# Lag sums on eight cores: direct blocks by DMA and VectorE, border pieces by their diagonals, statistics sooner

### What does this kernel compute?

```python
# layer 0
n = groupnorm(x, 32)
q, k, v = split(depthwise3x3(conv1x1(n, qkv_w), qkv_dw_w))      # 96 channels each
q, k = q / norm(q), k / norm(k)                                 # over all pixels, per channel
attn = softmax(einsum("bhcn,bhdn->bhcd", q, k) * 16 ** -0.5)    # 6 heads of 16 channels
x = x + conv1x1(einsum("bhcd,bhdn->bhcn", attn, v), proj_w)
# layer 1
n = groupnorm(x, 32)
w = (sigmoid(batchnorm(mean(n) @ w1.T)) @ w2.T + b2)            # 3x3 per sample and channel
x = x + depthwise3x3(n, w) + bias
```

### What was edited?

It does several things at once.

- The direct blocks of the lag sums are no longer selected by matmuls. Eight DMAs move them from `acc_sb` to partitions 0 to 95 (`parts`), VectorE adds the high and low halves, and adds each sum to the mirrored blocks while it reads those from PSUM. The third sum (`direct2`) needs no move. All six banks are copied by ScalarE.
- Of the border pieces, the k-by-q product alone is made in place of the two products of 96x192, and the diagonals of q and k come from ScalarE (squares), GpSimd (a running sum) and two matmuls with ones. Four border pieces stand ahead of the selections, one behind them, five behind the products of the lags.
- The statistics are taken every 2.9 blocks instead of 3.5, and what hangs on them begins 14 blocks sooner. The pairs of v run over blocks 91 to 490 instead of 105 to 510, and the last unit's taps and the bottom row's move from behind the loop into it.
- The sums over 13 lags are made by additions in halves instead of one strided reduction.
- SyncE's loads behind the loop stand in another order.

```diff
-STATS_STEP = 3.5
-EARLY = 94
-V_FIRST = 105
+STATS_STEP = 2.9
+EARLY = 80
+V_FIRST = 91
+V_END = 490
...
-V_STEP = (BLOCKS - 2 - V_FIRST) / (NU * UP)
+V_STEP = (V_END - V_FIRST) / (NU * UP)
+BOTTOM_AT = V_END + 10
...
-    return [n for n, (u, t) in enumerate(TAP_OF[:taps_done(LATE)])
-            if V_FIRST + int((u * UP + UP - 1) * V_STEP + 1 + (t - 1) * V_STEP * UP / FUSED) == block]
+    return [n for n, (u, t) in enumerate(TAP_OF)
+            if (V_FIRST + int((u * UP + UP - 1) * V_STEP + 1 + (t - 1) * V_STEP * UP / FUSED) if u < LATE else
+                V_END + 1 + t if u == LATE else BOTTOM_AT + 2 + t // 2) == block]
...
-RING_EARLY = 7
+RING_FIRST = 4
+RING_EARLY = 5
+ROW_PIECES = 6
...
+            sp.wait_ge(v_made, NU * UP)
+            first_x(0)
+            sp.wait_ge(coef_stored, 16)
+            sp.wait_ge(row_summed, BH)
+            sp.dma_start(selections[:, :], const[:, LATE_CONST:STATS_CONST]).then_inc(selections_loaded, 16)
+            sp.wait_ge(act_did, at(ACT_STEPS, "acc5"))
+            for kind, dx, load, slot, chunk, n in PARTS:
+                sp.dma_start(parts[kind][chunk * CHUNK:(chunk + n) * CHUNK, dx, :],
+                             acc_sb[slot * CHUNK:(slot + n) * CHUNK, load, :]).then_inc(parts_moved, 16)
+            sp.dma_start(lag_coef[:, :, :], coef_dram).then_inc(coef_loaded, 16)
+            sp.wait_ge(v_tap, taps_done(NU + 1))
+            first_x(1)
             for u in range(V_RING):
                 load_unit(u)
-            sp.wait_ge(v_made, NU * UP)
-            first_x(0)
+            sp.wait_ge(v_late_stored, 32)
+            first_x(2)
...
-                for half in range(2):
-                    ins = nc.tensor.matmul(bank(0)[0:C, half * QK:(half + 1) * QK],
-                                           ring_sb[0:n, j % 2, half * C:(half + 1) * C], ring_sb[0:n, j % 2, 0:QK],
-                                           start=(j == 0 and half == 0), stop=(j == len(EDGES) - 1),
-                                           skip_group_check=True)
-                ins = nc.tensor.matmul(bank(0)[0:C, 2 * QK:2 * QK + C], ring_sb[0:n, j % 2, QK:3 * C],
+                nc.tensor.matmul(bank(0)[0:C, 0:C], ring_sb[0:n, j % 2, C:QK], ring_sb[0:n, j % 2, 0:C],
+                                 start=(j == 0), stop=(j == len(EDGES) - 1), skip_group_check=True)
+                ins = nc.tensor.matmul(bank(0)[0:C, C:QK], ring_sb[0:n, j % 2, QK:3 * C],
                                        ring_sb[0:n, j % 2, QK:3 * C], start=False, stop=(j == len(EDGES) - 1),
                                        skip_group_check=True)
...
             pe.wait_ge(selections_loaded, 16)
-            dve("acc5")
-            act("acc4")
+            act("acc5")
             for dx in range(3):
...
-                for i, (a, k) in enumerate(DIRECT):
-                    if a == dx:
-                        nc.tensor.matmul(o[:, 0:len(dys) * C], const_("direct", 128)[:, i * C:(i + 1) * C],
-                                         acc_sb[:, k, (dys[0] + 2) * C:LAGN], start=first, stop=False,
-                                         skip_group_check=True)
-                        first = False
...
-            for k in (1, 3, 5):
-                step(nc.vector.tensor_copy(acc_sb[:, k, :], bank(k)[:, 0:LAGN]))
-
-            for n in range(taps_done(LATE), taps_done(NU + 1)):
-                tap(n)
...
+            dve.wait_ge(act_did, at(ACT_STEPS, "acc5"))
+            step(nc.vector.tensor_tensor(direct2[:, :], acc_sb[0:C, 0, :], acc_sb[0:C, 2, :], ALU.add))
+            dve.wait_ge(parts_moved, len(PARTS) * 16)
+            step(nc.vector.tensor_tensor(parts["H"][:, 1, :], parts["H"][:, 1, :], parts["L"][:, 1, :], ALU.add))
+            step(nc.vector.tensor_tensor(parts["H"][:, 0, :], parts["H"][:, 0, :], parts["L"][:, 0, :], ALU.add))
+            for dx, direct, first, d in ((0, parts["H"][:, 0, 2 * C:LAGN], 0, 3), (1, parts["H"][:, 1, :], 3, 5),
+                                         (2, direct2[:, :], 8, 5)):
+                pe(f"lags{dx}")
+                after(f"direct{dx}")
+                step(nc.vector.tensor_tensor(lags[0:C, first:first + d, 0:C],
+                                             bank(1 + dx)[0:C, 0:d * C].rearrange("p (d c) -> p d c", c=C),
+                                             direct.rearrange("p (d c) -> p d c", c=C), ALU.add))
...
-            step(nc.vector.reduce_sum(dots[:, :], dots_all[:, :, :].rearrange("p d a -> p a d"), AX))
+            sum_lags(dots_all, dots, "dots")
...
+            for k in (0, 2, 4):
+                take_sums(k)
+            ring_piece(0)
+            for k in (1, 3):
+                take_sums(k)
+            ring_piece(1)
+            take_sums(5)
```

More of the change, by code:

```diff
@@ L65, in held @@
             if name[0] in kinds and int(name.split()[1]) == dx]
-DIRECT = [(dx, k) for dx in range(3) for k in range(NLOADS) if held(k, dx, "HL")]
+PARTS = [("H", 1, 0, 3, 0, 1), ("H", 1, 1, 0, 1, 2), ("H", 0, 1, 2, 0, 2), ("H", 0, 5, 3, 2, 1),
+         ("L", 1, 2, 3, 0, 1), ("L", 1, 3, 0, 1, 2), ("L", 0, 3, 2, 0, 2), ("L", 0, 4, 0, 2, 1)]
+for _kind, _dx, _load, _slot, _chunk, _n in PARTS:
+    for _i in range(_n):
+        assert LOADS[_load][2][_slot + _i] == f"{_kind}{_chunk + _i} {_dx}"
 MIRROR = [(dx, k) for dx in range(3) for k in range(NLOADS) if held(k, -dx, "L")]
@@ L247 @@
 for _name, _n in (("ident", 128), ("avg_sum", C), ("off_head", C),
-                  ("counts", NL), ("ones", 128), ("near", MC), ("direct", len(DIRECT) * C), ("mirror", len(MIRROR) * C),
+                  ("counts", NL), ("ones", 128), ("near", MC), ("mirror", len(MIRROR) * C),
                   ("group_means", STATS_SETS * C), ("channel_sums", STATS_SETS * C)):
@@ L252 @@
 NCONST = _at
-LATE_CONST = CONSTS["direct"][0]
+LATE_CONST = CONSTS["mirror"][0]
 STATS_CONST = CONSTS["group_means"][0]
@@ L276, in constants @@
     part("near")[:, 0:128] = abs(p[:, None] // 2 - p[None] // 2) <= 1
-    for name, pairs, sign, kinds in (("direct", DIRECT, 1, "HL"), ("mirror", MIRROR, -1, "L")):
+    for name, pairs, sign, kinds in (("mirror", MIRROR, -1, "L"),):
         for i, (dx, k) in enumerate(pairs):
@@ L300 @@
 PE_STEPS = (["means0", "folded", "folded_v", "sums_turned"]
-            + [f"ring{j}" for j in range(RING_EARLY)] + [f"lags{dx}" for dx in range(3)]
+            + [f"ring{j}" for j in range(RING_FIRST)] + [f"lags{dx}" for dx in range(3)]
+            + [f"ring{j}" for j in range(RING_FIRST, RING_EARLY)]
             + [f"lag_w{j}" for j in range(7)] + [f"lag_qk{d}" for d in range(NL)]
-            + [f"ring{j}" for j in range(RING_EARLY, len(EDGES))] + ["ring_qk"]
-            + [f"lag_v{k}" for k in range(3)] + ["dots_t", "lags_turned", "dots_v0", "dots_v1", "logits", "dots_v2", "v_x"]
+            + [f"ring{j}" for j in range(RING_EARLY, len(EDGES))] + ["ring_dots"]
+            + [f"lag_v{k}" for k in range(3)] + ["ring_squares", "dots_t", "lags_turned", "dots_v0", "dots_v1", "logits", "dots_v2", "v_x"]
             + ["attn_proj", "x1_total", "mean_row", "v_quad", "x1_squares", "means1", "hidden", "dynamic",
@@ L310 @@
               "counts", "rect_rows_turned"]
-             + ["acc1", "acc3", "acc5", "lags0", "lags2"] + ["lag_w1", "lag_w3", "lag_w5"]
+             + ["direct2", "direct1", "direct0", "lags0", "lags1", "lags2"] + ["lag_w1", "lag_w3", "lag_w5"]
              + [f"lag_dots{d}" for d in range(NL)]
-             + ["dots", "dots_ring", "v_ring", "own", "own_sum", "norm_sq", "norm_inv", "norm_q", "dots_kq", "dots_k",
+             + ["dots_a", "dots_b", "dots_c", "dots_d", "dots", "own", "own_sum", "v_ring", "own_ring", "norm_sq",
+                "norm_inv", "norm_q", "dots_both", "dots_kq", "dots_k",
                 "masked", "max", "max_neg", "sum_inv", "attn", "v_total", "out_w", "mean_neg", "sums1", "out_w1"]
-             + [f"dots_v{k}" for k in range(3)] + ["v_lags", "v_dots", "v_quad"]
+             + [f"dots_v{k}" for k in range(3)] + ["v_lags_a", "v_lags_b", "v_lags_c", "v_lags_d", "v_lags", "v_dots", "v_quad"]
              + ["squares1", "mean1", "meansq1", "var1", "vareps1", "rstd1", "channel1", "pooled", "dyn_b2",
@@ L318 @@
              + ["spread0", "spread1", "spread2"])
-ACT_STEPS = (["std0", "folded_v"] + ["acc0", "acc2", "acc4"] + [f"ring{j}" for j in range(RING_EARLY)]
-             + ["lags1"] + ["lag_w0", "lag_w2", "lag_w4", "lag_w6"]
-             + [f"ring{j}" for j in range(RING_EARLY, len(EDGES))]
+ACT_STEPS = (["std0", "folded_v", "acc0", "acc2", "acc4", "ring0", "squares0", "acc1", "acc3", "ring1", "squares1",
+              "acc5", "ring2", "squares2", "ring3", "squares3", "ring4", "squares4"]
+             + ["lag_w0", "lag_w2", "lag_w4", "lag_w6"]
+             + [f"{name}{j}" for j in range(RING_EARLY, len(EDGES)) for name in ("ring", "squares")]
              + [f"lag_v{k}" for k in range(3)] + ["lags_turned"] + ["norm", "exp", "std1", "gate"])
@@ L448, in build @@
```

(103 more changed lines are left out.)

24 lines of the change are left out of this document (10 added, 14 removed).

### Where does the old version spend its time?

The page is one execution under the profiler, slowest core; times in us unless marked ns, Lnnn a source line. Parts: engine busy times, 40 slices in busy tenths (PEclk is TensorE's granted clock), DMA queues, the critical chain, the costliest instruction groups (busy, mean ns, idle before and its releaser), DMA issues.

```text
span 1192.6 us, 16101 instructions; the slowest of 8 cores (1189.2 to 1192.6 us)
## 1 busy us (share of the span) xinstructions
PE 1173.9 (98%) x6438; PEld 984.6 (83%) x6438; DVE 957.6 (80%) x1122; ACT 583.6 (49%) x982; POOL 130.7 (11%) x237
## 2 busy tenths in 40 slices
PE   8999999999999999999999999999999999999998
PEld 6888887777777777777777777777799999999998
DVE  2576655998999999989999998988875776777887
ACT  4233335756665666566666656563120443334455
POOL 2011020101010101010100100010200111111100
PEclk9999999999999999999999999999998999999999
DMA  9889663665767565756575757356949888887534
GB/s 278 288 266 307 203 175 106 148 177 141 190 146 192 136 189 131 206 131 177 154 177 154 179 142 176 89 124 137 288 134 247 254 245 250 266 256 249 192 116 162
DMA packets 44294, 225.86 MB, mean 189 GB/s; under 512 B 6828, under 2 KB 8202, under 8 KB 28187
## 3 DMA queue, kind: packets, MB, share of 16 engines
q0 software_dynamic: 20576, 119.95, 37.2%
q1 hardware_dynamic: 23274, 101.82, 28.9%
q10 hardware_dynamic: 370, 3.07, 0.9%
HBM read 147.39 MB, written 77.41 MB: 189 GB/s over the span
## 4 chain that ended last, share of the span: by engine, by line
PE 90%; DVE 4%; ACT 4%; issue 1%; DMA 0%; ACTq 0%; DVEq 0%
PE banks L782 50%; PE banks L1053 15%; PE banks L988 10%; PE banks L798 8%; DVE v_sum_b L1112 1%; DVE v_sum_a L1112 1%; PE banks L861 1%; PE banks L804 1%; PE banks L767 1%; ACT x_turned L1443 1%; ACT v_last_tap L1509 1%; PE banks L909 1%; ACT x_moving L1443 1%; PE banks L880 1%; PE banks L840 1%
## 5 line engine op out<-in xcount | busy, mean ns | idle before, releaser
L782 PE MATMUL banks<-x_moving,x_turned 128*128 128x480 f32 x3072 | 746.2, 397 | 0.0
L782 PEld LDWEIGHTS banks<-x_moving,x_turned 128*128 128x128 f32 x3072 | 575.3, 188 | 150.9 <-issue 65.1
L1112 DVE SCALAR_TENSOR_TENSOR v_sum_a<-v_rows_a,v_dw,v_sum_a 96x1024 f32<-96x1024 f32 (+2 forms) x168 | 273.0, 1648 | 31.5 <-ACT v_sum_a L1505 28.5
L1112 DVE SCALAR_TENSOR_TENSOR v_sum_b<-v_rows_b,v_dw,v_sum_b 96x1024 f32<-96x1024 f32 (+1 forms) x161 | 271.5, 1710 | 22.8 <-ACT v_sum_b L1505 20.0
L1623 ACT ACTIVATE y<-banks,bias_all 128x128 f32<-128x128 f32 x384 | 109.9, 370 | 162.2 <-PE banks L1053 162.2
L1373 DVE TENSOR_TENSOR bands<-constants,spread 128x264 f32<-128x264 f32 x384 | 140.6, 424 | 0.7 <-PE banks L1053 0.2
L798 PE MATMUL banks<-v_x,w_fold 96*96 96x512 f32 x256 | 131.6, 594 | 3.8 <-ACT v_rows_a L1483 3.0
L1443 ACT ACTIVATE x_moving<-x_turned_raw 128x768 fp32r<-128x768 f32 x110 | 87.6, 834 | 97.0 <-PE banks L782 78.2
L988 PE MATMUL banks<-out_w,v_in 97*128 97x128 f32 x1016 | 124.4, 282 | 0.6 <-DVE x_even L1330 0.6
L1098 DVE TENSOR_TENSOR x_turned<-x_turned_raw,x_turned 128x1152 fp32r<-128x1152 f32 x64 | 86.4, 1350 | 46.3 <-ACT x_turned L1443 46.2
L988 PEld LDWEIGHTS banks<-out_w,v_in 97*128 97x128 f32 x1016 | 121.0, 199 | 0.8 <-issue 0.7
(11 more groups left out here) (229 smaller groups left out, 639.0 us busy)
## 6 DMA issues: line engine op xcount, KB each, us to landing
x_turned_raw<-in_x_tiles SPq DMA_DIRECT2D x64, 576.0 KB, 6.5
v_x<-in_x_units POOLq DMA_DIRECT2D x32, 768.0 KB, 11.0
v_in<-v SPq DMA_DIRECT2D x32, 768.0 KB, 6.7
v<-v_last_tap POOLq DMA_DIRECT2D x31, 768.0 KB, 10.7
x_in<-in_x_blocks SPq DMA_DIRECT2D x24, 768.0 KB, 9.0
out<-y POOLq DMA_DIRECT2D x72, 256.0 KB, 6.0
v_x<-in_x_units POOLq DMA_DIRECT2D x12, 1024.0 KB, 8.5
v<-v_sum_a POOLq DMA_DIRECT2D x16, 768.0 KB, 7.7
```

Source lines behind the costliest of these rows:

```text
L782: ins = nc.tensor.matmul(bank(k)[:, 0:LAGN], xt[:, slot, start:start + 128], xm[:, p, first:first + 5, :].rearrange("p s c -> p (s c)"), s ...
L1112: return nc.vector.scalar_tensor_tensor(made, rows, v_dw[:, t:t + 1], made, ALU.mult, ALU.add)
```

### How fast was the old version?

| | before |
|---|---|
| median of 3 runs | 1194.36 us (1193.37 to 1209.77) |
| profiled execution, its own time | 1194.42 us |
| its span, slowest core (all cores) | 1192.6 us (1189.2 to 1192.6) |
| TensorE matmul busy | 1173.9 us (98%) |
| VectorE busy | 957.6 us (80%) |
| ScalarE busy | 583.6 us (49%) |
| chain that ended last | PE 90%, DVE 4%, ACT 4%, issue 1% |
| six lag matmuls per block (L782) | 746.2 us |

### What happened to the run time?

The kernel now needs 0.59% less time.

With the change the kernel takes 1188.6 us (median of 20 runs), before it 1194.29 us (median of 20 runs). In some executions of either kernel, cores of a die ran at a lower clock, as cores 0 and 1 did in the loop of the profiled execution of the changed kernel: the ratio leaves such executions out, and the page of the changed kernel, which is of core 0, is not read. The ratio is 0.9941, with a 95% interval of 0.9922 to 0.996: faster by 0.6%, about 7 us by the ratio and 5.7 us by the two medians. The fourteen executions in it lie between 1185.36 and 1189.29 us with the change, those before it between 1192.78 and 1195.51 us.

The account below looks back on a forecast made before the run. TensorE, busy 98% of the span, was taken to bound the kernel. 13.15 us saved less 3 us paid back made 10 us, from 1194.4 to 1184 us, range 1179 to 1191.

Parts of the forecast that it names:

- What leaves TensorE: Serial matmuls between loop and last stage: 6.77 us direct selections, 4.8 us border products, 1.58 us standing go; together 13.15 us.
- What is paid back in the stage: After the loop: the moved blocks' sums stand at about 12.5 us, TensorE arrives after about 11; 1.5 us lost.
- The moves by DMA bring 6.77 us: Between loop and last stage: direct selections leave TensorE's chain, 1.94 + 3.22 + 1.61 = 6.77 us saved.
- 1.5 us lost in the loop: In the loop: 1 us of TensorE waiting for denser statistics loads, perhaps 0.5 us for denser taps on VectorE.
- The way to the other side: Early loop: statistics loads saturate DMA, TensorE stands 10 us or more at group means, VectorE delays the loop; about 1199 us.

### Why was the prediction right in direction and too high in size?

The forecast was 1184 us, 10 us less than before, from 1179 to 1191 us; measured were 1188.6 us, about 7 us less by the ratio and 5.7 us less by the medians.

The main cause of what was measured: 11.6 us of matmuls and an old stand of 1.58 us (a stretch in which TensorE is idle) left the serial stage between the loop and the last stage. Two new stands of TensorE gave 4 to 8 us of it back, core by core: one of 1.7 to 2.3 us for the moved blocks, on three cores another of 2.5 to 2.8 us for the coefficients of the lags, and behind one of them the granted clock was halved for a while. With a border piece moved into the first stand and the moves of the direct blocks made as five, that stage took 43.1 to 43.2 us beside a stand of 0.4 to 1.4 us, instead of 47.3 to 51.5 us, and the kernel came to a ratio of 0.9911 instead of 0.9941.

- **What leaves TensorE: 6.77 us of direct selections, 4.8 us of wide border products and the old stand of 1.58 us, 13.15 us together.** Right. In the kernel that has neither low clock nor much standing, 12.4 us of the stage are gone; up to 0.4 us of the difference are the matmuls with ones for the diagonals, which the sum left out.
- **What is paid back in the stage, 1.5 us for the moved blocks.** This is the term that was mis-sized: it was 4 to 8 us, and by it the forecast gain is 3 us too large by the ratio. The stand itself was sized well, 1.7 to 2.3 us. But it was counted as its own length alone. The granted clock fell around its end, and the matmuls that make lag_w from the lag sums took 6.1 or 7.7 us instead of 4.4; or, on three cores, the clock held there, and fell at the next stand, where the 36 matmuls behind it took 9.0 to 9.3 us instead of 6.06. With both stands filled by matmuls without use, lag_w took 4.4 to 4.5 us and the clock was at 1.00 on every core, so that it was the stands that let it fall.
- **The coefficients were not in the sum at all.** The change puts their load, 1872 KB, behind the eight moves: it is issued 9.7 to 10.3 us after the loop's end and lands 11.3 to 12.4 us later, and TensorE stands up to 2.75 us for it. Before, it was issued with the loop's end. That the order costs this was there to be read in the diff; that it is still the better order was not: with the coefficients first, the moves landed about 7 to 8 us after issue instead of 2.4 to 2.7, TensorE stood 6 to 8 us, and the kernel took 1191.28 us.
- **The moves by DMA bring 6.77 us.** In the sum they did; in the kernel as it was changed they bring nothing that the runs can tell. With the direct blocks selected by matmuls again, and all else of the change, the ratio is 0.9941 as well, and that stage takes 49.7 us on every core instead of 47.3 to 51.5. Only with the border piece in the first stand and five moves for eight do they pay: 43.6 to 44.5 us of stage, and 0.9911.
- **1.5 us lost in the loop, for denser statistics and taps.** Too much: the loop ended at 819.9 to 821.2 us on cores 2 to 7, 0.3 us later on average. The DMA engines were full between 90 and 120 us (share 1.00, 332 GB/s instead of 309), VectorE waited 3 to 5 us for the statistics' loads, and TensorE was busy without a gap from 90 to 160 us. This excess of 1.2 us hides a part of what was paid back in the stage and not counted; that the time lies as near to the forecast as it does is luck to that extent.
- **The way to the other side, 1199 us by late statistics for which TensorE stands,** did not come: the loads were a little late for VectorE, and TensorE did not stand.
- **The range, 1179 to 1191 us, held, at its upper half.** Nothing behind it had the case of a core that draws two stands and a low clock, as three of the eight did in the profiled execution.

### What carries over to other kernels?

A wait of TensorE of some 2 us in a stretch of short matmuls is to be counted with what the clock does after it, here 1.7 to 3.3 us more, and the remedy that paid here is useful work moved into it, with fewer issues ahead of the load; the load asked for first made it worse. When work moves from an engine that is on the chain to a queue, add up the queue: the issues one by one, what stands behind them, and whether a large load ahead would hold the small ones. And when a change has several parts, run it without the one it is named after: here the rest alone gave the whole gain, as far as the ratios tell.

### What was not expected of the hardware?

- A stand of 1.37 to 1.58 us left TensorE's clock at full speed on every core that had one in this stage (1.58 us before the change, 1.37 us with the border piece moved and five moves for eight). Stands of 1.7 to 2.3 us were followed by a low stretch on some cores and not on others, of the same kernel in the same execution: lag_w took 4.44, 6.12 or 7.74 us.
- Four moves of 60 KB and four of 120 KB landed 2.4 to 2.7 us after their issue (medians, core 5), and after 6.9 to 7.9 us when 1872 KB had been requested 3.6 us ahead of the first, on the same queue. Merged to five they landed after 9.1 to 9.5 us, behind the same load.
- SyncE spent some 0.58 us on each of the eight moves, and 1.2 to 1.8 us on one of them: 5.6 to 6.2 us for eight, 3.8 to 4.6 us for five. The Trainium skill ("DMA: Bandwidth & Descriptors", Issuing engines are not separate DMA queues) calls the time of issuing usually small beside the DMA. Here one issue is a quarter of its move, 0.58 us beside 2.4; but the issues go one after another, and eight of them took 6 us, longer than any one move took to land.
